# Attention scores of three graph layers taken out of the projection instead of computed from its output

**Profile.** How to read it: one execution, slowest core, us unless ns; L and a number is a source line. 1 busy time by engine, 2 the same in 40 slices (tenths; PEclk the granted TensorE clock), 3 DMA queues, 4 the chain that set the end, 5 groups by cost and what they waited for, 6 DMA issues and landing times.

```text
span 3188.6 us, 39274 instructions
## 1 busy us (share of the span) xinstructions
PE 2831.6 (89%) x11843; PEld 1873.7 (59%) x11844; DVE 1934.1 (61%) x3795; ACT 1148.6 (36%) x1901; POOL 130.5 (4%) x187
## 2 busy tenths in 40 slices
PE   5996999998789999888968799889999898996993
PEld 4664566665456666554656544478887555565772
DVE  6888999986799999566331234586652334632113
ACT  1223788883268888512023311121121220201110
POOL 0000000000000000000001310000000000000113
PEclk9998999999899999999969899989999999997997
DMA  3000111101011111101145621122213110114536
GB/s 96 20 15 34 61 51 53 51 25 45 32 50 48 48 55 41 45 6 35 54 158 198 196 95 55 44 80 89 81 52 125 39 49 15 35 62 145 188 117 210
DMA packets 81802, 231.05 MB, mean 72 GB/s; under 512 B 14333, under 2 KB 27079, under 8 KB 79177
## 3 DMA queue, kind: packets, MB, share of 16 engines
q1 hardware_dynamic: 58410, 165.02, 14.2%
q0 software_dynamic: 16144, 47.16, 5.0%
q10 hardware_dynamic: 7125, 17.28, 1.6%
HBM read 177.71 MB, written 54.43 MB: 73 GB/s over the span
## 4 chain that ended last, share of the span: by engine, by line
PE 40%; DVE 6%; DMA 5%; issue 2%; ACT 1%; SPq 0%; POOL 0%; ACTq 0%; DVEq 0%; POOLq 0%
PE psum L1209 16%; PE psum L1045 10%; PE psum L1353 5%; PE psum L1362 4%; PE psum L1176 2%; DMA arena<-y_rows,arena 1%; DVE arena L1819 1%; PE psum L1301 1%; DMA arena<-xn_rows,arena 1%; PE psum L1340 1%; DVE arena L1965 1%; DMA arena<-raw 1%; DMA arena<-in_L_w 0%; ACT arena L1650 0%; PE psum L1335 0%
## 5 line engine op out<-in xcount | busy, mean ns | idle before, releaser
L1045 PE MATMUL psum<-arena 128*125 128x384 f32 (+1 forms) x1776 | 639.8, 518 | 4.4 <-ACT arena L1443 4.2
L1238 PE MATMUL psum<-arena 125*65 125x313 f32 (+1 forms) x1920 | 573.9, 431 | 16.2 <-DVE arena L1953 11.1
L1209 PE MATMUL psum<-arena 125*125 125x256 f32 (+3 forms) x2040 | 510.8, 411 | 4.8 <-DVE arena L2028 4.2
L1045 PEld LDWEIGHTS psum<-arena 128*125 128x125 f32 x1776 | 331.0, 189 | 282.2 <-issue 111.6
L1209 PEld LDWEIGHTS psum<-arena 125*125 125x125 f32 x2040 | 381.9, 188 | 123.6 <-DVE arena L2028 4.5
L1238 PEld LDWEIGHTS psum<-arena 125*65 125x65 f32 x1920 | 261.4, 138 | 237.3 <-issue 17.3
L1978 DVE SCALAR_TENSOR_TENSOR arena<-arena,edge_counts 125x625 f32<-125x625 f32 x480 | 381.6, 805 | 26.2 <-ACT arena L1555 26.2
L1229 PE MATMUL psum<-arena,spread 126*125 126x313 f32 x1240 | 380.5, 428 | 4.0 <-DMA arena<-r_rows 1.6
L1542 ACT ACTIVATE arena<-arena,el 125x625 f32<-125x625 f32 x464 | 374.3, 807 | 0.0
L1909 DVE CUSTOM_DVE_ANT_0 arena<-arena,no_edge_bias 125x1250 bf16<-125x1250 f32 x250 | 363.5, 1454 | 1.4 <-DMA arena<-el_rows 0.9
L1229 PEld LDWEIGHTS psum<-arena,spread 126*125 126x125 f32 x1240 | 233.3, 189 | 119.8 <-issue 5.5
(11 more groups left out here) (220 smaller groups left out, 2644.3 us busy)
## 6 DMA issues: line engine op xcount, KB each, us to landing
arena<-el_rows SPq DMA_DIRECT2D x49, 610.4 KB
arena<-in_L_ffn_W SPq DMA_DIRECT2D x16, 1152.0 KB, 9.1
y_rows<-arena SPq DMA_DIRECT2D x47, 384.0 KB, 2.6
arena<-r_rows SPq DMA_DIRECT2D x22, 610.4 KB
arena<-in_L_w SPq DMA_DIRECT2D x16, 768.0 KB, 6.2
raw<-arena POOLq DMA_DIRECT2D x38, 250.0 KB, 3.7
arena<-raw SPq DMA_DIRECT2D x8, 1000.0 KB
arena<-in_x SPq DMA_DIRECT2D x20, 375.0 KB
```

The source lines that it names most:

```text
L1045: ins = e.matmul(bank[0:P, 0:w], L.xt[u][:, k, :], L.w_sb[:, k, at:at + w], start=(k == 0), stop=(k == L.KT - 1))
L1209: ins = e.matmul(banks[2 + 2 * (j % 2) + c][0:P, 0:w], Ph[half][:, s, d * P:(d + 1) * P], (L.zh[u] if L.spill else L.z)[:, s, at:at + w], ...
L1238: ins = e.matmul(o, L.z[:, s, h, :], Ph[half][:, s, at:to], start=(s == 0), stop=(s == T - 1))
```

**Starting point.**

| what | value |
|---|---|
| time, median of 3 runs | 3189.67 us (3188.9 to 3191.8) |
| the profiled execution, its own time | 3190.26 us |
| its span | 3188.6 us |
| PE, DVE, ACT busy in the span | 2831.6, 1934.1, 1148.6 us |
| granted TensorE clock, mean | 0.942 |

**Computes.**

```python
def _gat_layer(x, W, attn_l, attn_r, bias, src, dst, num_heads, head_dim, use_elu):
    N = x.shape[0]
    z = (x @ W).reshape(N, num_heads, head_dim)
    el = jnp.sum(z * attn_l, axis=-1)
    er = jnp.sum(z * attn_r, axis=-1)
    e = jax.nn.leaky_relu(el[src] + er[dst], NEG_SLOPE)
    m = jax.ops.segment_max(e, dst, num_segments=N)
    ex = jnp.exp(e - m[dst])
    denom = jax.ops.segment_sum(ex, dst, num_segments=N)
    alpha = ex / denom[dst]
    msg = alpha[:, :, None] * z[src]
    out = jax.ops.segment_sum(msg, dst, num_segments=N)
    out = out + z
    out = out + bias.reshape(1, num_heads, head_dim)
    if use_elu:
        out = jax.nn.elu(out)
    return out.reshape(N, num_heads * head_dim)
```

**Modification.** The projection's weights get extra columns (24, 24 and 2) that hold the weights times the attention vectors, so its second half yields `el` and `er` for each tile; ScalarE copies them out. Those columns are made on the chip by TensorE (`weigh`: 36 products, each with 128 columns loaded and 24 or 2 moved), from a transposed copy of the weights and a sparse form of the vectors, both new inputs that are loaded by DMA (the weights again as 2.25 MB). For the first layer this stands after `graph_begin`, ahead of the first block of edges; for the second and third it stands in the layer before, ahead of `spread_r(0)`. VectorE computes no scores in the three layers. In the second and third layer, `spread_el` of tiles 0 to 3 comes two tiles earlier, and VectorE takes the first group's maximum between the last preparations of tiles.

```diff
@@ -134,6 +134,8 @@
         self.prep, self.spill, self.add_z = prep, spill, add_z
         self.batched = width == 64
         self.late = k_tiles == 16
+        self.told = not spill and not self.late
+        self.extra = 2 * heads if self.told else 0
 
         self.groups = [(g, min(4, k_tiles - g)) for g in range(0, k_tiles, 4)]
 
@@ -141,12 +143,12 @@
             self.chunks = [(h * width, width) for h in range(heads)]
             self.ring = 2
         else:
-            self.chunks = [(0, self.F // 2), (self.F // 2, self.F // 2)]
+            self.chunks = [(0, self.F // 2), (self.F // 2, self.F // 2 + self.extra)]
...
-        self.vectors = 48 if bias else 32
+        self.vectors = 16 * bias + 32 * (not self.told)
...
-            L.w_sb = carve(P_AT, 128, L.KT * L.F).rearrange("p (k f) -> p k f", k=L.KT)
+            L.w_sb = carve(P_AT, 128, L.KT * (L.F + L.extra)).rearrange("p (k f) -> p k f", k=L.KT)
+            if L.told:
+                L.wt = carve(P_AT + CK * (C + 24), 128, CK * C).rearrange("p (f k) -> p f k", f=CK)
+                L.spots = carve(Z_AT + 9060, 128, CK * L.extra).rearrange("p (f e) -> p f e", f=CK)
+                L.wa = carve(Z_AT + 9210, 128, CK * L.extra).rearrange("p (k e) -> p k e", k=CK)
+                L.turned_w, L.turned_a = A["L0_wt" + L.name[1]], A["L0_spots" + L.name[1]]
...
-            for u, r in enumerate((L.al, L.ar)):
+            for u, r in enumerate(() if L.told else (L.al, L.ar)):
...
+        def load_turned(e, L):
+
+            e.dma_start(L.spots, L.turned_a.rearrange("(f p) e -> p f e", p=128)).then_inc(L.wt_in, 16)
+            e.dma_start(L.wt, L.turned_w.rearrange("(f p) k -> p f k", p=128)).then_inc(L.wt_in, 16)
...
+            if L is layers[1]:
+                e.wait_ge(L.tp_ready, L.since["tp_ready"] + len(L.groups))
+                load_turned(e, layers[2])
...
             graph_sync(e)
+            load_turned(e, layers[0])
             load_first_tiles(e, layers[0], range(2))
             for part in range(2):
                 load_projection(e, layers[0], part)
+            e.wait_ge(layers[0].wa_ready, 1)
+            load_turned(e, layers[1])
...
+        def weigh(e, L, bank):
+
+            e.wait_ge(L.wt_in, L.since["wt_in"] + 32)
+            for k in range(CK):
+                for f in range(CK):
+                    ins = e.matmul(bank[:, k * L.extra:(k + 1) * L.extra], L.wt[:, f, k * 128:(k + 1) * 128], L.spots[:, f, :],
+                                   start=(f == 0), stop=(f == CK - 1))
+            ins.then_inc(L.wa_ready, 1)
...
+            if L.told and L is not layers[0]:
+                e.wait_ge(L.wa_in, L.since["wa_in"] + 1)
...
                 graph_begin(e)
+                weigh(e, L, banks[3])
                 told = graph_span(e, 0)
...
-                with e.Fori(1 if L.late else 0, HT - 2) as i:
+                with e.Fori(1 if L.late else 0, HT - 3) as i:
                     for u in range(2):
                         both(2 * i + u, u, False)
+                both(T - 6, 0, False)
+                spread_el(range(0, 4))
+                both(T - 5, 1, False)
                 both(T - 4, 0, False)
-                spread_el(range(0, 4))
                 both(T - 3, 1, False)
                 both(T - 2, 0, True)
                 spread_el(range(4, 8))
...
+            following = layers[layers.index(L) + 1] if L.batched else None
+            if following is not None:
+                weigh(e, following, banks[4])
+                e.wait_ge(following.wa_kept, following.since["wa_kept"] + 1)
             spread_r(0)
             if L.batched:
...
+        def keep_weighed(e, L, bank, o):
+
+            e.wait_ge(L.wa_ready, L.since["wa_ready"] + 1)
+            src = bank[:, 0:CK * L.extra].rearrange("p (k e) -> p k e", k=CK)
+            return e.activation(o, src, ACT.Copy)
...
+                    if L.told and c == 1:
+                        e.activation(L.elr[:, t, :], bank[0:P, w:w + L.extra], ACT.Copy).then_inc(L.scored, 1)
                     ins = e.activation(o, s, ACT.Copy)
...
             if L.batched:
+                following = layers[layers.index(L) + 1]
+                keep_weighed(e, following, banks[4], following.wa).then_inc(following.wa_kept, 1)
                 e.wait_ge(L.el_out, L.since["el_out"] + 16)
...
-            def score(t, u, behind=None):
-
+            def score(t, u):
+
+                if L.told:
+                    return
...
-                zt = L.z[:, t, :, 0:64]
-                for r in range(2):
-                    st.wait()
-                    st.add(e.tensor_tensor(L.prod, zt, L.al_b[r], ALU.mult))
-                    if behind is not None:
-                        behind(r)
-                    st.wait()
-                    ins = e.tensor_reduce(L.elr[:, t, r * L.H:(r + 1) * L.H], L.prod, AX.X, ALU.add)
-                    if r == 0:
-                        st.add(ins)
...
+        EARLY_MAXES = [0, 2, 4, 7, T]
...
-            if not L.batched and L.inner is not None:
-                e.memset(L.z_ones, 1.0).then_inc(L.ones, 1)
-            max_part(0, range(T))
+            if L is layers[0]:
+                max_part(0, range(T))
+            for t in range(T - 2 if L is layers[0] else T - 6, T - 2):
+                prep(t + 2, t % 2, t // 2 + 1)
+                if t == T - 3 and not L.batched and L.inner is not None:
+                    e.memset(L.z_ones, 1.0).then_inc(L.ones, 1)
+                score(t, t % 2)
+                max_part(0, range(EARLY_MAXES[t - T + 6], EARLY_MAXES[t - T + 7]))
             score(T - 2, 0)
-            max_part(1, range(T))
+            max_part(1, range(0, HT + 1))
             score(T - 1, 1)
-
+            max_part(1, range(HT + 1, T))
+
+            e.wait_ge(L.scored, L.since["scored"] + 2 + T)
...
+    for n in range(3):
+        a[f"L0_wt{n}"] = np.ascontiguousarray(a[f"L0_gnn_W{n}"].T)
+        heads, width = a[f"L0_gnn_al{n}"].shape
+        spots = np.zeros((heads, width, 2, heads), np.float32)
+        for r, name in enumerate(("al", "ar")):
+            for h in range(heads):
+                spots[h, :, r, h] = a[f"L0_gnn_{name}{n}"][h]
+        a[f"L0_spots{n}"] = np.ascontiguousarray(spots.reshape(heads * width, 2 * heads))
+
```

More of the change, by code:

```diff
@@ L164, in __init__ @@
             added=(ADDS * heads + MORE + moved_before(heads)) * self.batched, rb2_in=[16 * n * self.batched for n in of_rest],
+            wt_in=32 * self.told, wa_ready=self.told, wa_kept=self.told and self.inner is not None, wa_in=self.told,
             sums_sb=2 * heads * self.batched, back=2 * heads * self.batched,
@@ L185, in __init__ @@
         self.sums_sb = signals["sums_sb"]
+        self.wt_in = signals["wt_in"]
+        self.wa_ready = signals["wa_ready"]
+        self.wa_kept = signals["wa_kept"]
+        self.wa_in = signals["wa_in"]
         self.back = signals["back"]
@@ L336, in graph_transformer @@
             sums_sb=sem("sums_sb"),
+            wt_in=sem("wt_in"),
+            wa_ready=sem("wa_ready"),
+            wa_kept=sem("wa_kept"),
+            wa_in=sem("wa_in"),
             back=sem("back"),
@@ L430, in graph_transformer @@
                 L.sums = carve(Z_AT + T * 12 * 65, 65, HALF)
-                L.last_sums = [carve(P_AT + CK * C + half * HALF, 65, HALF) for half in range(2)]
+                L.last_sums = [carve(P_AT + CK * (C + 24) + half * HALF, 65, HALF) for half in range(2)]
             else:
@@ L612, in load_projection @@
             rows = slice(part * L.KT // 2, (part + 1) * L.KT // 2)
-            e.dma_start(L.w_sb[:, rows, :], L.W.rearrange("(k p) f -> p k f", p=128)[:, rows, :]).then_inc(L.w_in[part], 16)
+            e.dma_start(L.w_sb[:, rows, 0:L.F], L.W.rearrange("(k p) f -> p k f", p=128)[:, rows, :]).then_inc(L.w_in[part], 16)
         def load_vectors(e, L):
@@ L936, in _ @@
             e.sem_inc(L.p_ready, 4)
-            e.sem_inc(L.scored, 2)
             e.sem_inc(L.out_done, 2)
@@ L970, in graph_begin @@
             e.wait_ge(gs["zero"], 1)
-        def graph_span(e, b):
[L974 to L980, removed]
+        def weigh(e, L, bank):
[5 more added lines that the diff above has]
+            ins.then_inc(L.wa_ready, 1)
+        def graph_span(e, b):
+            return (e.value_load(tab[0:1, b:b + 1], min_val=0, max_val=GROUPS - 1),
+                    e.value_load(tab[0:1, T + b:T + b + 1], min_val=1, max_val=GROUPS),
+                    e.value_load(tab[0:1, 2 * T + b:2 * T + b + 1], min_val=0, max_val=T * GROUPS))
         def graph_block(e, b, lo, hi, before):
@@ L1068, in project_with_graph @@
                             e.wait_ge(L.w_in[c], L.since["w_in"][c] + L.totals["w_in"][c])
+                        e.wait_ge(L.wa_in, 1)
                     if b >= 2:
@@ L1404, in gat_scalar @@
             if L is layers[0]:
+                e.sem_inc(L.scored, 2)
                 e.sem_inc(L.xt_ready, 2)
@@ L1424, in keep @@
                     at, w = L.chunks[c]
```

(46 more changed lines are left out.)

**After the run.** Change in run time: +0.46%.

The kernel with the change takes 3202.9 us (median of 6 runs, 3201.15 to 3206.11) against 3189.22 us (6 runs, 3183.48 to 3191.8) before. The ratio is 1.0046, with a 95% interval of 1.0034 to 1.0057: it is slower by 13.7 us, where 14 us of gain were forecast.

The account below looks back on a forecast made before the run. Between projection and heads, TensorE's waits for VectorE's late scores and maxima were taken as the limit. 29.7 + 4 - 5 - 8 - 5 = 15.7 us gained, less about 2 for small steps: 3189.7 - 14 = 3176 us, range 3166 to 3188.

Parts of the forecast that it names:

- the strongest way to a slower kernel: Passes run cold at 0.228 us, 16 us each time, doubled weights delay the start 10 us more: about 3198 us; slower: 0.09.
- The waits for late scores vanish: Between projection and heads in the first three layers, TensorE's waits of 10.53, 12.27 and 6.86 us nearly vanish: 29.7 us gained.
- The spread behind runs warm: After the waits, the spread may take 2.42 us, not 4.56: 2 us in each of two twelve-head layers, 4 us gained.
- Extra columns: 24 extra columns on the 384 of half the projection's products cost 0.25 us a tile, 5 us over two layers.
- The products in the two tails: Making columns right before the spread, for second and third layer, partly hides under VectorE's last maximum: 4 us each, 8 us lost.
- Making the first layer's columns: Ahead of the first edge block, low clock and new loads coming first make it 5 us later, little of it absorbed.
- What the heads start earlier stays won: The heads after a projection keep VectorE busy 19.51 of 20 us, so what they start earlier should stay won.

**Why the prediction was wrong.**

The forecast was 3176 us, a gain of 14 us; the change cost 13.7 us, so the time lies 26.9 us above the forecast. The main cause has two parts: the small products that make the score columns ran at the low clock, and a new order of VectorE's work also held in two layers that it doesn't suit. With the first mended (128 columns moved) the kernel took 17.9 us less, with the second 11.9 us, with both 29.7 us.

**The low clock of the small products, 17.9 us.** The forecast gave each set of 36 products (72 passes of TensorE) 7 us, at most 8.7 us, by the price of a pass at 2.4 GHz. Here lies the step that failed. That price was right only for as long as the clock stood: in the tail of the first layer the first 19 weight loads began at 0.100 us each, then the granted clock fell to 1.2 GHz with TensorE never idle, and the rest came at 0.209 us; the sets took 13.42 and 14.18 us, and 15.52 us at the start, where the passes came at the slow pace throughout (some 0.21 us each). With 128 columns moved in each product instead of 24 or 2 (the same loads, the same output) the clock stayed at 2.4 GHz in the tails, a set took 8.21 us in the tails and 10.81 us at the start, and the kernel took 3185.02 instead of 3202.9 us. The forecast had named passes at the low clock as the strongest way to a slower kernel, but gave them no weight in its sum: it counted on a high clock because TensorE would no longer pause, and did not see that the clock can fall during these products. (Its time for that case, 3198 us, doesn't follow from its terms either: 29.7 us gained against 5, three times 16 and 10 us make about 3223 us.)

The page "TensorE: Matmul & The Clock Gate" of the Trainium skill, in its section "Part 1: The HAM clock gate", says that the throttled state is the default and that activity releases it; the trace agrees as to the two levels, and adds that an engine which is occupied without a gap (11.48 of 11.50 us) can still fall to the lower one. The same page, in its section "LDWEIGHTS (loading the stationary operand)", says that the time of a load goes by its columns; its formula gives 107 ns for 128 (an estimate by the page). From one load to the next it was 0.100 us at 2.4 GHz, which fits roughly, and 0.209 us at 1.2 GHz, which is twice that.

**The order of maxima in layers that keep their old scores, 11.9 us.** The forecast spoke of the first three layers only, as the change's description does, which calls the second stage untouched. But the condition in the code leaves out the first layer, not the last two. In the fourth layer two to three maxima now stand between a tile's scores and the next tile's preparation, on which ScalarE and through it TensorE wait: 0.82, 1.71 and 2.53 us at three tiles where it did not wait before, and behind the last of these waits the clock was low for some 3 us (0.52 from 2018 to 2021 us). Four maxima stand behind the last score, where TensorE's wait grew from 2.03 to 4.78 us in the fourth layer and from 4.17 to 7.19 us in the fifth. In the first three layers those four cost nothing, because the scores no longer pass through VectorE (in the third, TensorE's wait at that point stayed at 4.17 us); in the last two they are on the path. From the start of the projection to the spread of the row terms the fourth layer took 10.05 us longer than before the change, the fifth 1.81 us (245.92 against 244.11 us). With the old order put back in these two layers alone the kernel took 3190.98 us.

The other steps, in the order of the sum:

- *The waits for late scores vanish, 29.7 us.* Right. Before the change TensorE stood idle 10.53, 12.27 and 6.86 us for them, after it no longer. Where nothing was put into the gap, in the third layer, the time won stayed: the spread of the row terms came 7.03 us nearer to the start of the last tile's projection (19.93 us before, 12.90 us after).
- *The spread behind runs warm, 4 us.* Wrong in the changed kernel: 4.56 and 4.31 us. It was 2.45 us once the products moved 128 columns.
- *Extra columns, 5 us.* Right: a tile's products went from 7.91 to 8.15 us, 2.4 us in each of two layers.
- *The products in the two tails, 4 us each.* Mis-sized. Some of them do hide under VectorE's last maximum, as supposed, but only 2.75 and 2.65 us; the spread began 11.05 and 11.81 us after VectorE had its row terms ready. With 128 columns moved it began 5.85 and 5.83 us after them. What is added on top lies wholly on the path: making the columns twice at all three places cost 47.6 us, 42.8 us of it the second sets.
- *Making the first layer's columns, 5 us later.* Mis-sized: the new loads didn't hold TensorE up, as the set began 4.00 us before the time at which the first edge block had begun before the change; but it took 15.52 us, so that this block began 11.35 us later. Little was absorbed, as forecast: the last tile's products were still 11.32 us later (261.32 against 250.00 us).
- *What the heads start earlier stays won.* Right, as far as the traces show: with 128 columns moved the spread of the row terms began 11.59 us earlier than in the changed kernel in the first layer (273.97 against 285.56 us), 20.85 us earlier in the second (843.09 against 863.94) and 22.33 us earlier in the third (1404.43 against 1426.76); nothing won in one layer was given back by its heads.

With the clock held up and the last two layers in their old order the kernel took 3173.19 us, 15.8 us less than before the change, which is close to the forecast's 14 us. That its sum came out so well is partly luck: in that kernel's trace the first edge block was 5.78 us late and not 5, and the products cost 5.85 and 5.84 us in the two tails and not 4. Gains that the forecast hadn't counted made up for it: the second layer's second spread took 2.42 instead of 4.06 us, and from the first edge block to the last tile's products the first layer took 219.43 instead of 220.74 us, in spite of the extra columns.

Left open: 3.5 us that the changed kernel's profiled execution lost in the first expert part. From the making of its list of rows to the fourth layer's projection it took 219.24 us, against 215.73 us before the change, and 217.29, 216.26, 217.49 and 215.22 us in the four other kernels, without a pattern that follows their edits. That the clock has a part in this scatter was not tried.

**What to carry to other kernels.**

When work is moved to TensorE, price its small products at the low clock too, and add what runs behind them; then measure them with more columns moved as well, since padding the moved operand with zeros can be cheaper than moving few columns (8.21 us against 13.42 us for the same 72 weight loads). Read the condition under which a new order holds, not its description: an order that pays where a producer has left an engine costs where the producer is still there. A gap that opens before a fixed-order stage is worth its whole length only if nothing is put into it.

**What was not expected of the hardware.**

- TensorE's granted clock fell from 2.4 to 1.2 GHz during 72 back-to-back passes with 128 columns loaded and 24 moved, about 2 us after they began in the changed kernel, and did not fall with 128 columns moved. How much of a set ran at the low clock differs between executions: with 2 columns moved, the same set in the second layer took 14.18 us in the changed kernel and 11.39 us in the kernel with the late layers' order put back.
- Over five times as many moved columns (128 instead of 24) made the same weights' products faster, 8.21 instead of 13.42 us.
